# Projected values in a cross attention: three matmuls of at most 65 columns where two of 194 and 97 stood

**Profile.** How to read it: one execution, slowest core, us unless ns; L and a number is a source line. 1 busy time by engine, 2 the same in 40 slices (tenths; PEclk the granted TensorE clock), 3 DMA queues, 4 the chain that set the end, 5 groups by cost and what they waited for, 6 DMA issues and landing times.

```text
span 266.8 us, 5604 instructions; the slowest of 8 cores (263.8 to 266.8 us)
## 1 busy us (share of the span) xinstructions
PE 241.9 (91%) x2150; PEld 168.7 (63%) x2150; DVE 189.1 (71%) x446; ACT 148.1 (55%) x333; POOL 135.9 (51%) x165
## 2 busy tenths in 40 slices
PE   7787999997899999999898999999999999999990
PEld 3434554764667755445543787888887978888640
DVE  2889859935975564878959878668768677766444
ACT  1464845754758545266446557567666675566410
POOL 6056025993379652267321666575666657563111
PEclk9998569999979999999999999999999999999997
DMA  5999800000000001800000033213312330330000
GB/s 148 237 253 330 276 16 0 4 0 1 2 0 0 2 1 33 187 2 2 0 2 0 10 86 92 58 39 92 95 41 55 92 95 19 77 64 0 2 0 21
DMA packets 6984, 16.24 MB, mean 61 GB/s; under 512 B 2502, under 2 KB 3527, under 8 KB 6510
## 3 DMA queue, kind: packets, MB, share of 16 engines
q1 hardware_dynamic: 6958, 15.89, 23.6%
HBM read 8.36 MB, written 0.13 MB: 32 GB/s over the span
## 4 chain that ended last, share of the span: by engine, by line
PE 60%; DVE 23%; POOL 5%; ACT 4%; DMA 3%; issue 3%; SPq 1%; POOLq 0%; DVEq 0%; ACTq 0%
PE ps L1021 8%; PE ps L537 7%; PE ps L1006 5%; PE ps L1007 5%; PE ps L978 5%; DVE xmax L1914 4%; PE ps L1023 4%; DMA ct<-in_mask 3%; PE ps L901 2%; DVE pr_l L1646 2%; PE ps L1038 2%; POOL pr_l L1415 2%; DVE raw_tok L1905 2%; POOL keys_l L1415 2%; DVE pr_l L1977 2%
## 5 line engine op out<-in xcount | busy, mean ns | idle before, releaser
L1415 POOL TENSOR_TENSOR pr_l<-home 128x512 f16<-128x512 f32 (+1 forms) x66 | 63.5, 969 | 47.8 <-ACT home L1348 46.7
L1348 ACT ACTIVATE home<-ps 128x512 f32<-128x512 f32 (+1 forms) x84 | 47.5, 566 | 30.6 <-PE ps L1007 28.9
L1914 DVE TENSOR_REDUCE xmax<-ps 128x1 f32<-128x512 f32 x72 | 48.0, 684 | 11.8 <-PE ps L978 10.6
L1021 PE MATMUL ps<-c_tok,home 128*128 128x194 f16 (+1 forms) x312 | 49.7, 247 | 1.4 <-DVE pr_l L1977 1.2
L1023 PE MATMUL ps<-c_tok,pr_l 128*128 128x97 f16 (+1 forms) x312 | 46.1, 205 | 0.0
L1006 PE MATMUL ps<-home,wg 128*128 128x256 f16 (+1 forms) x156 | 39.1, 274 | 0.0
L537 PE MATMUL ps<-quiet 128*128 128x512 bf16 x123 | 35.8, 411 | 1.3 <-POOL quiet L1417 1.3
L1021 PEld LDWEIGHTS ps<-c_tok,home 128*128 128x128 bf16 (+1 forms) x312 | 30.3, 97 | 3.2 <-DVE pr_l L1977 1.9
L1023 PEld LDWEIGHTS ps<-c_tok,pr_l 128*128 128x128 f16 (+1 forms) x312 | 30.3, 97 | 1.1
L1007 PE MATMUL ps<-raw_tok,wu 66*128 66x256 f16 (+1 forms) x104 | 26.0, 273 | 0.0
L537 PEld LDWEIGHTS ps<-quiet 128*128 128x128 bf16 x123 | 12.4, 106 | 10.1 <-issue 1.7
(11 more groups left out here) (326 smaller groups left out, 573.4 us busy)
## 6 DMA issues: line engine op xcount, KB each, us to landing
wg<-keys_h SPq DMA_DIRECT2D x6, 200.1 KB, 2.7
wg<-keys_l SPq DMA_DIRECT2D x6, 200.1 KB, 3.8
wg<-in_wg SPq DMA_DIRECT2D x1, 1088.0 KB, 15.2
wu<-in_wu SPq DMA_DIRECT2D x1, 1088.0 KB, 17.1
wd<-in_wd SPq DMA_DIRECT2D x1, 1088.0 KB, 19.4
wu<-keys_h SPq DMA_DIRECT2D x5, 200.1 KB, 4.1
wg<-ct SPq DMA_DIRECT2D x4, 200.1 KB, 3.0
home<-in_pack SPq DMA_DIRECT2D x1, 768.0 KB, 11.5
```

Source lines behind the costliest of these rows:

```text
L1021: mm(o, xp_high(n, k_, q0, P), c_tok[0:k_, kt, :, :].rearrange("p a c -> p (a c)"), start=(p == 0 and j == 0 and t == 0), stop=False, skip ...
L1348: fn(xp[0:k_, n % 3, 0:w], bank(CROSS_BANK[n % 3], k_, 0, w), ACT.Exp, scale=XD ** -0.5).then_inc(xexp_done, 1)
L1415: sub = lambda to, a, b: g_.tensor_tensor(to, a, b, ALU.subtract)
L1914: red(xmax[:, q // 3, q % 3:q % 3 + 1], bank(b, P, 0, PARTS[q % 3][1]), AX.X, ALU.max).then_inc(xmax_read, 1)
```

**Timings so far.**

- median of 3 runs: 268.68 us
- profiled execution: its time, and its span on the slowest core: 268.63 us, 266.8 us
- cores, span: 263.8 to 266.8 us
- cores, granted TensorE clock: 0.962 to 0.984
- PE, PEld busy: 241.9 us (91%), 168.7 us (63%)
- DVE, ACT, POOL busy: 189.1 us (71%), 148.1 us (55%), 135.9 us (51%)
- chain that ended last: PE 60%, DVE 23%, POOL 5%, ACT 4%, DMA 3%, issue 3%
- values of the 12 heads, x312 each, busy: 194 columns 49.7 us, 97 columns 46.1 us
- ACT averages 128x97 in the window 165 to 257 us: x21, 341 ns
- DVE subtraction 128x512 (line 1977): x18, 717 ns
- DVE subtraction 128x512 in the self attentions (line 1646): x20, 732 ns
- matmuls on constants (line 537): x123, 35.8 us

**Reference program.**

```python
q = (query @ Wq.T + bq).reshape(b, tq, H, DH)      # 256 queries, H = 12, DH = 64
k = (cross @ Wk.T + bk).reshape(b, tc, H, DH)      # 1601 context tokens of 96 values
v = (cross @ Wv.T + bv).reshape(b, tc, H, DH)
scores = jnp.einsum('bqhd,bkhd->bhqk', q, k) / jnp.sqrt(jnp.float32(DH))
scores = jnp.where(key_padding_mask[:, None, None, :], -jnp.inf, scores)
attn = jax.nn.softmax(scores, axis=-1)
out = jnp.einsum('bhqk,bkhd->bqhd', attn, v).reshape(b, tq, INNER)
return out @ Wo.T + bo
```

**Patch.** Each head's values are projected first. `value` makes them by three matmuls of 128 columns for one key tile and a pair of heads, four tiles to a piece, three pieces to a pair; `last` makes the short tile of four or two pairs. ScalarE writes the high half, VectorE (`value_low`, `last_low`) the low half. Wv is transposed by `flips`; three of the four parts of `fold` before (the last makes another layer's matrix) go. In the head's values three matmuls of 65, 64 and 65 columns take the place of two of 194 and 97. Two heads share a bank of sums, and division, turning and output happen once for a pair, with Wo alone as the matrix. The pieces of pair 0 lie behind the first cross attention and in the experts, those of pairs 1 and 2 in the experts, those of pair 3 in the second self attention, those of pairs 4 and 5 and the short tile of these two inside the 12-head cross attention. The pieces of the keys move by one place. Several tiles get new homes, and some of the matmuls on constants go.

```diff
-KEYS_IN_EXPERTS = [0, 2, 4, 8, 10, 13]
-FOLDS_IN_EXPERTS = [6, 12]
 SIDE = 2
 
-IN_EXPERTS = sorted([(c, "keys", 10 + k) for k, c in enumerate(KEYS_IN_EXPERTS)] + [(c, "fold", 1 + k) for k, c in enumerate(FOLDS_IN_EXPERTS)])
-SIDE_JOBS = [("fold", 0)] + [("keys", j) for j in range(10)] + [job[1:] for job in IN_EXPERTS] + [("keys", j) for j in range(16, 24)] + [("fold", 3), ("fold", 4)]
-FOLD_AT = [SIDE_JOBS.index(("fold", k)) for k in range(5)]
+VW = 2 * XD + 1
+V_TILES = [range(0, 4), range(4, 8), range(8, 12)]
+FIRST_FOUR, LAST_TWO = (0, 1, 2, 3), (4, 5)
+IN_EXPERTS = {0: ("keys", 9), 2: ("keys", 10), 4: ("keys", 11), 6: ("keys", 12), 8: ("keys", 13), 9: ("value", 0, 2), 10: ("keys", 14),
+              11: ("value", 1, 0), 12: ("flips", 1), 13: ("value", 1, 1), 14: ("value", 1, 2), 16: ("value", 2, 0), 19: ("value", 2, 1), 22: ("value", 2, 2)}
+IN_CROSS = {(1, 1): ("value", 4, 0), (3, 1): ("value", 4, 1), (5, 1): ("value", 4, 2), (5, 3): ("last", 1), (7, 1): ("value", 5, 0),
+            (7, 3): ("value", 5, 1), (9, 1): ("value", 5, 2)}
+
+SIDE_JOBS = ([("fold", 0), ("flips", 0)] + [("keys", j) for j in range(8)] + [("value", 0, 0), ("keys", 8), ("value", 0, 1)] + list(IN_EXPERTS.values())
+             + [("keys", 15), ("last", 0)] + [("keys", j) for j in range(16, 21)] + [("value", 3, part) for part in range(3)]
+             + [("keys", j) for j in range(21, 24)] + [("fold", 1)])
+ALL_JOBS = SIDE_JOBS + list(IN_CROSS.values())
 KEYS_AT = [SIDE_JOBS.index(("keys", j)) for j in range(24)]
+STAGED = [job for job in SIDE_JOBS if job[0] == "keys" or job == ("flips", 0)]
+PIECES = [job for job in ALL_JOBS if job[0] in ("value", "last") or job == ("flips", 1)]
 
 
...
-                elif k < 4:
-                    for j in range(4):
-                        h = 4 * (k - 1) + j
-                        m = mm(bank(SIDE, DC + 1, j * D, D), x1wv[:, h, :], x1wo[:, h, :], start=(j == 0), stop=True, skip_group_check=True)
                 else:
                     for e in range(2):
                         m = mm(bank(SIDE, P, e * D, D), f_we[:, e, :], p2["f_wo"], start=(e == 0), stop=True, skip_group_check=True)
...
+            def flips(k):
+
+                pe.wait_ge(side_used, SIDE_JOBS.index(("flips", k)))
+                pe.wait_ge(pack3_in, 16)
+                for j in range(4 if k else 8):
+                    m = flip(bank(SIDE, DC + 1, j * XD, XD), x1wv[:, 8 * k + j, :], ident[P - XD:, P - XD:])
+                m.then_inc(side_ready, 1)
+
+            def piece(o, kt, k_, pair, first):
+
+                keys_, heads = slice(kt * P, kt * P + k_), slice(pair * P, (pair + 1) * P)
+                mm(o, c_h[0:DC + 1, keys_], wv_h[:, heads], start=first, stop=False, skip_group_check=True)
+                mm(o, c_h[0:DC + 1, keys_], wv_l[:, heads], start=False, stop=False, skip_group_check=True)
+                return mm(o, c_l[:, keys_], wv_h[0:DC, heads], start=False, stop=True, skip_group_check=True)
+
+            def value(pair, part, b=SIDE):
+
+                job = ("value", pair, part)
+                pe.wait_ge(side_used, ALL_JOBS.index(job))
+                if pair in LAST_TWO:
+                    pe.wait_ge(side_used, ALL_JOBS.index(("flips", 1)) + 1)
+                else:
+                    pe.wait_ge(keys_made, STAGED.index(("flips", 0)) + 1)
+                for j, kt in enumerate(V_TILES[part]):
+                    m = piece(bank(b, P, j * P, P), kt, P, pair, j == 0)
+                m.then_inc(side_ready, 1)
+
+            def last(k, b=SIDE):
+
+                pe.wait_ge(side_used, ALL_JOBS.index(("last", k)))
+                for j, pair in enumerate((FIRST_FOUR, LAST_TWO)[k]):
+                    m = piece(bank(b, LASTK, j * P, P), NK - 1, LASTK, pair, j == 0)
+                m.then_inc(side_ready, 1)
+
...
                 scores(i, (4, 5))
                 values(i, 2)
                 values(i, 3)
+                if i:
+                    value(3, 0)
                 scores(i, (6, 7))
                 warm(FILL[i][3], 3)
                 scores(i, (8, 9))
                 values(i, 4)
                 values(i, 5)
+                if i:
+                    value(3, 1)
                 scores(i, (10, 11))
                 heads_turned(i, 0)
                 warm(FILL[i][4], 7)
                 values(i, 7)
                 if i:
                     output(i, 0)
-                warm(1, 7)
+                    value(3, 2)
+                else:
+                    warm(1, 7)
                 side(i, 22)
                 values(i, 8)
                 values(i, 9)
...
             def context_attention():
                 context_maxima(0)
                 turn_tile(1, 1, TAIL_BANK[1])
-                keys(0)
+                flips(0)
                 context_query(1)
                 warm(4, 6)
                 context_maxima(1)
-                keys(1)
+                keys(0)
                 context_shift(0)
                 warm(5, 6)
                 context_shift(1)
...
                 pe.wait_ge(cexp_done, 4)
                 warm(4, 7)
                 pe.wait_ge(csum_copied, 1)
                 for t in range(QT):
-                    mm(bank(TAIL_BANK[t], P, 0, D + 1), xo[:, cols(t)], p0["x0v"][0:DC + 1, :], start=True, stop=True).then_inc(layer_out.sem, 1)
-                warm(4, 7)
-                keys(NPAIR + 2)
-                warm(5, 7)
+                    mm(bank(TAIL_BANK[t], P, 0, D + 1), xo[0:DC + 1, cols(t)], p0["x0v"][0:DC + 1, :], start=True, stop=True).then_inc(layer_out.sem, 1)
+                warm(1, 7)
+                value(0, 0)
+                keys(NPAIR + 1)
+                warm(2, 7)
+                value(0, 1)
+                warm(2, 7)
 
...
                 for c in range(EC + 1 + DOWN_LAG):
                     if c <= EC:
                         up(c)
-                    if c in KEYS_IN_EXPERTS:
-                        keys(10 + KEYS_IN_EXPERTS.index(c))
-                    elif c in FOLDS_IN_EXPERTS:
-                        fold(1 + FOLDS_IN_EXPERTS.index(c))
+                    if c in IN_EXPERTS:
+                        if c == 16:
+                            pe.wait_ge(xw_made, 1)
+                        job(*IN_EXPERTS[c])
                     if c == ROUTED:
...
+                keys(15)
+                pe.wait_ge(down_copied, 1)
+                for t in range(QT):
+                    flip(bank(TAIL_BANK[t], P, 0, P), yt[:, cols(t)], ident).then_inc(layer_out.sem, 1)
+                warm(2, 7)
+                last(0)
+                warm(1, 7)
                 keys(16)
-                pe.wait_ge(down_copied, 1)
-                for t in range(QT):
-                    flip(bank(TAIL_BANK[t], P, 0, P), yt[:, cols(t)], ident).then_inc(layer_out.sem, 1)
-                warm(5, 7)
-                keys(17)
-                warm(3, 7)
+                warm(2, 7)
...
-                    pe.wait_ge(xsum_read, h - 1)
+                pair, e = divmod(h, 2)
+                if p == 0 and e == 0:
+                    pe.wait_ge(value_ones, len(vals))
+                    pe.wait_ge(side_used, ALL_JOBS.index(("value", pair, 2)) + 1)
+                    pe.wait_ge(side_used, ALL_JOBS.index(("last", 0 if pair in FIRST_FOUR else 1)) + 1)
+                    if pair >= 2:
+                        pe.wait_ge(xsum_read, pair - 1)
                 for j, (kt, k_) in enumerate(CROSS_TILES[p]):
+                    high, low = vals[pair][0:k_, kt, e, 0:XD + 1], vals[pair][0:k_, kt, e, XD + 1:]
                     for t in range(QT):
-                        o, q0 = bank(SUM_BANK[h % 2], P, t * 2 * (DC + 1), 2 * (DC + 1)), j * SEQ + t * P
-                        mm(o, xp_high(n, k_, q0, P), c_tok[0:k_, kt, :, :].rearrange("p a c -> p (a c)"),
-                           start=(p == 0 and j == 0 and t == 0), stop=False, skip_group_check=True)
-                        m = mm(o[:, 0:DC + 1], xp_l[0:k_, n % 3, q0:q0 + P], c_tok[0:k_, kt, 0, :], start=False,
-                               stop=(p == NPAIR - 1 and j == 1), skip_group_check=True)
-                if p == NPAIR - 1:
+                        o, q0 = bank(SUM_BANK[pair % 2], P, (2 * t + e) * (XD + 1), XD + 1), j * SEQ + t * P
+                        mm(o, xp_high(n, k_, q0, P), high, start=(e == 0 and p == 0 and j == 0 and t == 0), stop=False, skip_group_check=True)
+                        mm(o[:, 0:XD], xp_high(n, k_, q0, P), low, start=False, stop=False, skip_group_check=True)
+                        m = mm(o, xp_l[0:k_, n % 3, q0:q0 + P], high, start=False, stop=(p == NPAIR - 1 and j == 1), skip_group_check=True)
+                if p == NPAIR - 1 and e:
                     m.then_inc(xsum_out, 1)
 
-            def sums_turned(h):
-                pe.wait_ge(xsum_read, h + 1)
-                pe.wait_ge(xq_lo_done, min(h + 4 + h % 2, XH))
-                for t in range(QT):
-                    m = flip(bank(MISC, DC + 1, t * P, P), oq[:, t, :], ident)
```

(171 more changed lines are left out.)

207 lines of the change are left out of this document (127 added, 80 removed).

**Outcome.** Slower: a run takes 5.2% more time than it did.

The change made the kernel slower: 283.15 us (281.55 to 284.53, 4 runs) against 269.28 us (268.07 to 270.01) of the kernel before on the same chips, a ratio of 1.052 with a 95% interval of 1.043 to 1.060. The profiled execution took 284.53 us, its cores' spans 275.6 to 282.5 us. All ratios here leave out executions in which the cores of one die ran longer at a lower clock, or that took over 1.5% more than the kernel's fastest.

The account below looks back on a forecast made before the run. TensorE, almost never idle, was taken to set the cross attention's pace. Terms: -12 + 4 - 1 + 3 + 1 + 1.5 + 1.5 = -2, or 266.7 us; 0.7 us for filled waits gave 266.0, range 261.0 to 270.0.

Parts of the forecast that it names:

- the 272 us named as the worst: Whole kernel: GpSimd and VectorE eat the stage's saving at every step while every earlier piece is paid in full.
- The cross attention gains 9 us: 12-head cross attention: TensorE's sum falls 12 us, 4 us taken off for waits, about 1 us more from stage end and start.
- The rate of the values: Cross attention: three matmuls of 65, 64 and 65 columns take about 30 ns each, 90 ns instead of 127.
- TensorE's sum: Cross attention: values 11.7 us less, turning and output 4.6 less, seven joining pieces 4.4 more; 12 us less in all.
- The allowance of 4 us for waits: Cross attention: estimated waits on GpSimd's 1.04 us subtraction as a step shrinks from about 1.16 to 1.01 us.
- The experts cost 3 us more: Experts, TensorE 96% busy: seven pieces and a turning (about 5.1 us) replace two folds (about 2 us).
- The first low half, between the first cross attention's residual and its statistics, costs 1 us: After the first cross attention: the first value piece's low half sits on VectorE between residual and statistics, 1 us.
- The short tile's low halves behind the experts' normalisation cost 1.5 us: Experts' end: last tile's low halves follow the third normalisation; the key piece behind stands ahead of TensorE's turning; about 1.5 us.
- Three low halves in the second self attention cost 1.5 us: Second self attention: three low halves of 0.7 us each on VectorE cost about 1.5 us.
- Early pieces fill old waits, 0.7 us: Stages before the 12-head cross attention: part of the earlier pieces fills existing waits, saving some 0.7 us more.

**Why the prediction was wrong.**

The kernel was forecast at 266.0 us, one per cent faster, with a chance of 0.13 for slower. It took 283.15, 5.2% slower, beyond the 272 us named as the worst. Times of stages below are medians of the eight cores of one profiled execution, read from the traces.

**The main cause.** Of each value piece TensorE makes, ScalarE writes the high half (0.60 us) and VectorE then the low half (0.69 us), and the next job on the same PSUM bank (a part of the memory that matmuls write) waits in TensorE's in-order queue for both. Thirteen such pieces were put into stages whose own chain runs through VectorE and TensorE. With VectorE's thirteen low halves alone left out, everything else in place, the kernel took 269.58 us, a ratio of 1.004 to the kernel before in place of 1.052: these low halves carry nearly the whole loss. The five stages ahead of the 12-head cross attention were then 0.9, 2.3, 2.5, 1.7 and 5.0 us shorter than after the change. It was still no gain: these five stages together were then 6.9 us longer than before the change, and the cross attention 7.5 shorter. With the high halves left out too, so that only the pieces' matmuls stood there (below: with matmuls alone), the ratio was 0.992 by three executions of ten (1.005 by all; the median core took 2 us less than before), and without the pieces at all 0.987. The thirteen low halves are about 9.4 us of VectorE time (12 of 0.69, four short ones of 0.28 in the thirteenth); the ratio puts their cost at about 13 us (0.048 of 269).

How it comes about was tested with all the work in place. Three low halves were put one step later in VectorE's queue and one piece behind a key piece: the two stages concerned gave back 2.1 and 1.5 us. In the first the clock was full before and after, so there it is the order in the queues; in the second about half of it is the clock. Filling the waits with 26 matmuls on constants brought the granted clock from 0.66 to 0.72 up to 1.00 in three stretches of core 0 and gave back 3.6 us in two stages by the median, 7.7 us in three stages on the core that had been slowest. The device time moved less, to a ratio of 1.044 (1.038 to 1.050, against 1.043 to 1.060), because a single core set the time: in the profiled execution core 4, which ran 10 us of the cross attention at half clock. In all four the median core took about 4 us less than after the change. The rest of the 13 us was not split further, between VectorE's time on the layers' own chain and waits that no run took away.

**The cross attention gains 9 us: right in kind, too large by 2.** Measured 122.3 to 115.1 us, 7.2. The rate of the values was right: 0.03 us for a matmul of 65 columns. What was too large is TensorE's sum: its busy time there fell by 10.1 us on core 3 (117.9 to 107.8), not by 12. The allowance of 4 us for waits was enough, as its idle time grew by 2.8 (4.4 to 7.2), but it named the wrong engine. It was to be GpSimd's subtraction (1.04 us against a step of 1.01); TensorE's waits for it came to 0.7 us on core 3, while those for VectorE's maxima, in whose queue the new low halves stand, rose from 2.1 to 4.2 us.

**The experts cost 3 us more: the step that failed most, 9.2 us measured.** It priced the seven pieces by TensorE's time alone, because that engine was 96% busy in a stretch that holds most of the experts. That part was nearly right: TensorE's busy time in the ascent (first to last up projection) and the descent (last up to last down projection) rose by 3.9 us on core 3. What it put at nothing is waiting: the idle time rose by 5.3 us. In the descent, 6.0 us before, the stage took 7.5 with matmuls alone and also 7.5 with the high halves; the further 2.5 us to 10.0 come with the low halves. A busy engine was taken for the only one that matters, though what it waits for next is a product that VectorE makes, and VectorE now stood up to 1.45 us for ScalarE with that product behind it. Of the ascent (23.5 to 28.7 us) 2.3 us go with the low halves. The rest is not settled: it took 25.1 us without pieces, 27.4 with matmuls alone and 26.4 with the high halves as well, which no theory here orders.

**The first low half, between the first cross attention's residual and its statistics, costs 1 us: right.** The stretch grew by 1.5 us (6.1 to 7.6). It is 6.7 with the low halves alone left out, so 0.9 us are theirs, and 6.4 with the matmuls alone.

**The short tile's low halves behind the experts' normalisation cost 1.5 us: right place, half the size.** The stage grew by 3.2 us. TensorE stood 2.59 us ahead of the key piece behind them, and the 4.3 us from the second half of that wait on had a mean granted clock of 0.61. Without the low halves the stage was 1.7 us shorter, and with the matmuls alone it was back at 5.0 us. The clock was not in the sum; with the wait filled with matmuls on constants, it gave 0.8 us back.

**Three low halves in the second self attention cost 1.5 us: wrong, 5.4 measured.** Their own VectorE time is 2.1 us. What was missed is the way back: on the slowest core TensorE stood 1.10 and 1.42 us for them, with the last groups' values queued behind, and the 8 us after the first wait ran at 0.57 of the clock. Before the change the stage took 34.3 us. It took 33.8 with matmuls alone, 34.7 with high halves too and 36.9 with all the work in place and the waits filled with matmuls on constants, so about half of the 5.4 us is the clock. That share differs by core: core 6, at full clock through most of this stage, took 37.2 us, core 3 took 42.5.

**Early pieces fill old waits, 0.7 us: not so.** On the slowest core before the change TensorE's waits in the second self attention were for VectorE (2.1 us) and ScalarE (0.2 us), so a job that needs these two engines does not fit into them. Only its matmuls do: with these alone the self attention was 0.5 us shorter than before.

Behind the waits 128-column matmuls follow by 0.11 us and otherwise by 0.06 us, and filling the waits brought full clock back. The Trainium skill (TensorE: Matmul & The Clock Gate, "What's actually happening") describes a gate between 1.2 and 2.4 GHz that follows how busy TensorE has lately been; the trace agrees.

**What to carry to other kernels.**

Price a side job by its round trip, not by its first engine: who must read its result before the bank is free, where that read stands in each engine's queue, and what stands behind it. TensorE's matmuls on constants can be replaced by real ones where nothing behind them waits for another engine (with the pieces' matmuls alone, no stage but the experts' grew by more than 0.3 us); otherwise the filler's place is taken by a wait, and the clock can go with it. A stage in which one engine is over 90% busy may still be led, job by job, by the engine that feeds it.

**What the runs showed of the hardware.**

A wait of 1.1 us in a part of the kernel where TensorE had been busy at full clock was followed by 8 us at a mean granted clock of 0.57 on core 3, while core 6 of the same execution had the same wait and kept 1.00 there. Short waits can cost more than their length, and not the same on every core: in the profiled executions the spans of the eight cores spread over 6.9 us (275.6 to 282.5) after the change and over 3.0 us before it.

One core can set the time of eight. With the waits filled, core 4 ran 10.2 us of the 12-head cross attention, from 163.4 us on, at a granted clock of 0.50, took 119.6 us for the stage where the other seven took 115.0, and spanned 278.9 us where they spanned 273.0 to 275.3. With the pieces' matmuls alone the spread was 1.4 us in the profiled execution, but in eight of ten one core took 267.3 to 269.8 us against a median core of at most 264.3. A comparison of two kernels by the slowest core alone mixes this with what the change does.
